# Two orders of work changed in a two-layer attention and expert kernel: weight splits in the last stage, statistics and masks in the first

### What does this kernel compute?

```python
x = x + tanh(g_xattn[0]) * L0_xattn(layernorm(x), ctx, ...)   # top 2 of the allowed sets (itok), softmax, mix of ctx rows
x = x + tanh(g_ffn[0])   * L0_ffn(layernorm(x), ...)          # 32 experts, top 6, at most 192 rows each, plus a shared one
x = x + tanh(g_xattn[1]) * L1_xattn(layernorm(x), ctx, ctx)   # 16 heads, causal mask
x = x + tanh(g_ffn[1])   * L1_ffn(layernorm(x), ...)          # 8 experts, top 2, inner width 352, plus a shared one
# L1_ffn, one expert: silu(x @ gw) * (x @ uw) @ dw, weighted by the router
```

### What does the change do?

In the fourth stage DVE makes both low parts of the next tile's weights before it copies the inner rows; before, the copy stood between them. At the start of the stage the first gate weights are split before the first rows' parts, on ACT and on DVE, with waits of their own. In the first stage DVE takes the first two blocks' statistics ahead of the masks and of the first mean, and on PE the query product and the first block's turnings stand ahead of the mean products. The numbers of idle matmuls (`rest`) change in the first stage, later ones are renumbered, and 14 are added at the end of the third.

```diff
 # first stage, the orders of PE and DVE (cut)
-PE_1 = "rest.0 qbias rest.1 mean.0 rest.2 flip.0.0 mean.1 flip.0.1 query flip.0.2 flip.0.3 rest.3 flip.1.0 rest.4 flip.1.1 match.0 ...
+PE_1 = "rest.0 qbias rest.1 query flip.0.0 flip.0.1 rest.2 flip.0.2 rest.3 flip.0.3 rest.4 mean.0 rest.5 flip.1.0 mean.1 flip.1.1 match.0 ...
-DVE_1 = "bqb mask1 mask2 stat.0.0 stat.0.1 stat.0.2 stat.0.3 eps.0 means.0 rsq.0 stat.1.0 stat.1.1 stat.1.2 stat.1.3 eps.1 stat.2.0 rsq.1 ...
+DVE_1 = "bqb stat.0.0 stat.0.1 stat.0.2 stat.0.3 eps.0 rsq.0 stat.1.0 stat.1.1 stat.1.2 stat.1.3 eps.1 mask1 mask2 means.0 stat.2.0 rsq.1 ...
-PE_3 = "rest.34 gates.0 ... down3.3.3 rest.40 turnl1"
+PE_3 = "rest.35 gates.0 ... down3.3.3 rest.41 turnl1 rest.42"
 RESTS = [
     (14, 0, None, None),
-    (14, 0, None, None),
-    (9, 0, None, None),
+    (13, 0, None, None),
     (3, 2, None, None),
-    (3, 3, None, None),
+    (3, 2, None, None),
+    (14, 2, None, None),
+    (12, 2, None, None),
     (2, 4, None, None),
-    (2, 4, None, None),
-    (2, 5, None, None),
+    (4, 4, None, None),
+    (4, 5, None, None),
     (2, 5, None, None),
...
     (4, 5, ('pt', 3), None),
+    (14, 5, ('pt', 3), None),
 ]
...
-        act4 = "turnt.0 wht.0.0 wht.0.1 " + words(lambda n: f"silut.{n} " + (f"turnt.{n + 1} wht.{n + 1}.0 wht.{n + 1}.1 " if n + 1 < NT else "") + (f"yt.{n - 1}" if n else ""), NT) + f" yt.{NT - 1}"
-        dve4 = "turnt.0 wlt.0.0 wlt.0.1 " + words(lambda n: (f"turnt.{n + 1} " if n + 1 < NT else "") + f"mult.{n} " + (f"wlt.{n + 1}.0 " if n + 1 < NT else "") + f"flipt.{n} " + (f"wlt.{n + 1}.1" if n + 1 < NT else ""), NT)
+        act4 = "wht.0.0 turnt.0 wht.0.1 " + words(lambda n: f"silut.{n} " + (f"turnt.{n + 1} wht.{n + 1}.0 wht.{n + 1}.1 " if n + 1 < NT else "") + (f"yt.{n - 1}" if n else ""), NT) + f" yt.{NT - 1}"
+        dve4 = "wlt.0.0 turnt.0 wlt.0.1 " + words(lambda n: (f"turnt.{n + 1} " if n + 1 < NT else "") + f"mult.{n} " + (f"wlt.{n + 1}.0 wlt.{n + 1}.1 " if n + 1 < NT else "") + f"flipt.{n}", NT)
...
                 elif kind == "wht":
-                    if b == 0:
+                    if b == 0 and j == 0:
                         e.wait_ge(l_w1, 64)
+                        e.wait_ge(s_dve, dv("slots"))
+                        e.wait_ge(s_pe, pe("down3", 3, 3))
+                    elif b == 0:
                         e.wait_ge(s_pe, pe_end3)
                         e.wait_ge(s_dve, dve_end3)
                         e.wait_ge(l_o[0], 128)
```

More of the change, by code:

```diff
@@ L55, in constants @@
     return c, l1
-PE_1 = "rest.0 qbias rest.1 mean.0 rest.2 flip.0.0 mean.1 flip.0.1 query flip.0.2 flip.0.3 rest.3 flip.1.0 rest.4 flip.1.1 match.0 flip.1.2 flip.1.3 matcht.0 rest.5 match.1 rest.6 matcht.1 flip.2.0 rest.7 wturn.0 rest.8 mix.0.0 mix.0.1 mean.2 flip.2.1 rest.9 flip.2.2 flip.2.3 wturn.1 mix.0.2 mix.0.3 match.2 mix.1.0 mix.1.1 mean.3 matcht.2 mix.1.2 rest.10 flipb.0.0 rest.11 flipb.0.1 mix.1.3 rest.12 flipb.0.2 rest.13 wturn.2 flipb.0.3 rest.14 mix.2.0 route.0 rest.15 routet.0 mix.2.1 mix.2.2 flip.3.0 rest.16 flipb.1.0 mix.2.3 rest.17 flipb.1.1 rest.18 count.0 flipb.1.2 rest.19 flipb.1.3 rest.20 route.1 flip.3.1 flip.3.2 routet.1 rest.21 flip.3.3 rest.22 list.0 match.3 upp.0.0 matcht.3 count.1 gate.0.0 flipb.2.0 rest.23 flipb.2.1 rest.24 flipb.2.2 gate.0.1 upp.0.1 flipb.2.3 rest.25 route.2 down1.0.0 wturn.3 routet.2 rest.26 mix.3.0 mix.3.1 list.1 mix.3.2 mix.3.3 upp.1.0 rest.27 gate.1.0 down1.0.1 flipb.3.0 flipb.3.1 rest.28 count.2 flipb.3.2 rest.29 flipb.3.3 rest.30 route.3 upp.1.1 routet.3 upp.2.0 gate.1.1 list.2 down1.0.2 gate.2.0 rest.31 down1.1.0 count.3 down1.1.1 upp.2.1 gate.2.1 down1.0.3 down1.1.2 list.3 rest.32 down1.1.3 rest.33 down1.2.0 down1.2.1 down1.2.2 turn.0 down1.2.3"
@@ new lines @@
+PE_1 = "rest.0 qbias rest.1 query flip.0.0 flip.0.1 rest.2 flip.0.2 rest.3 flip.0.3 rest.4 mean.0 rest.5 flip.1.0 mean.1 flip.1.1 match.0 flip.1.2 flip.1.3 matcht.0 rest.6 match.1 rest.7 matcht.1 flip.2.0 rest.8 wturn.0 rest.9 mix.0.0 mix.0.1 mean.2 flip.2.1 rest.10 flip.2.2 flip.2.3 wturn.1 mix.0.2 mix.0.3 match.2 mix.1.0 mix.1.1 mean.3 matcht.2 mix.1.2 rest.11 flipb.0.0 rest.12 flipb.0.1 mix.1.3 rest.13 flipb.0.2 rest.14 wturn.2 flipb.0.3 rest.15 mix.2.0 route.0 rest.16 routet.0 mix.2.1 mix.2.2 flip.3.0 rest.17 flipb.1.0 mix.2.3 rest.18 flipb.1.1 rest.19 count.0 flipb.1.2 rest.20 flipb.1.3 rest.21 route.1 flip.3.1 flip.3.2 routet.1 rest.22 flip.3.3 rest.23 list.0 match.3 upp.0.0 matcht.3 count.1 gate.0.0 flipb.2.0 rest.24 flipb.2.1 rest.25 flipb.2.2 gate.0.1 upp.0.1 flipb.2.3 rest.26 route.2 down1.0.0 wturn.3 routet.2 rest.27 mix.3.0 mix.3.1 list.1 mix.3.2 mix.3.3 upp.1.0 rest.28 gate.1.0 down1.0.1 flipb.3.0 flipb.3.1 rest.29 count.2 flipb.3.2 rest.30 flipb.3.3 rest.31 route.3 upp.1.1 routet.3 upp.2.0 gate.1.1 list.2 down1.0.2 gate.2.0 rest.32 down1.1.0 count.3 down1.1.1 upp.2.1 gate.2.1 down1.0.3 down1.1.2 list.3 rest.33 down1.1.3 rest.34 down1.2.0 down1.2.1 down1.2.2 turn.0 down1.2.3"
@@ L60 @@
 ACT_1 = "tanh rlog.0 norm.0.0 norm.0.1 turn1.0.0 norm.0.2 norm.0.3 turn1.0.1 rlog.1 msb turn1.0.2 norm.1.0 turn1.0.3 norm.1.1 turn1.1.0 turn1.1.1 rlog.2 norm.1.2 norm.1.3 matchc.0 turn1.1.2 turn1.1.3 norm.2.0 norm.2.1 pexp.0 matchc.1 wt.0 pexp.1 norm.2.2 norm.2.3 turn1.2.0 turn1.2.1 turn1.2.2 rlog.3 wt.1 turn1.2.3 matchc.2 rlogb.0 normb.0.0 normb.0.1 pexp.2 turn1b.0.0 turn1b.0.1 normb.0.2 normb.0.3 turn1b.0.2 wt.2 turn1b.0.3 rlogb.1 routec.0 soft1.0 norm.3.0 soft2.0 norm.3.1 normb.1.0 soft3.0 turn1b.1.0 normb.1.1 normb.1.2 turn1b.1.1 turn1b.1.2 normb.1.3 norm.3.2 turn1b.1.3 turn1.3.0 routec.1 turn1.3.1 soft1.1 norm.3.3 soft2.1 turn1.3.2 turn1.3.3 soft3.1 rlogb.2 matchc.3 normb.2.0 silu1.0.0 normb.2.1 normb.2.2 turn1b.2.0 turn1b.2.1 pexp.3 turn1b.2.2 silu1.0.1 normb.2.3 turn1b.2.3 routec.2 wt.3 soft1.2 soft2.2 rlogb.3 soft3.2 normb.3.0 normb.3.1 silu1.1.0 turn1b.3.0 normb.3.2 turn1b.3.1 normb.3.3 turn1b.3.2 turn1b.3.3 routec.3 soft1.3 soft2.3 soft3.3 silu1.1.1 silu1.2.0 silu1.2.1 turn.0"
-DVE_1 = "bqb mask1 mask2 stat.0.0 stat.0.1 stat.0.2 stat.0.3 eps.0 means.0 rsq.0 stat.1.0 stat.1.1 stat.1.2 stat.1.3 eps.1 stat.2.0 rsq.1 stat.2.1 stat.2.2 stat.2.3 eps.2 stat.3.0 stat.3.1 means.1 stat.3.2 stat.3.3 rsq.2 score.0 top.0 pdif.0 pair.0 score.1 top.1 xadd.0.0 pdif.1 pair.1 eps.3 statb.0.0 xadd.0.1 statb.0.1 xadd.0.2 xadd.0.3 means.2 statb.0.2 statb.0.3 epsb.0 xadd.1.0 xadd.1.1 rsqb.0 statb.1.0 xadd.1.2 score.2 top.2 pdif.2 means.3 pair.2 xadd.1.3 statb.1.1 statb.1.2 statb.1.3 epsb.1 xadd.2.0 rsq.3 rsqb.1 statb.2.0 plus1.0 relu.0 xadd.2.1 plus3.0 statb.2.1 root0.0 xadd.2.2 rank.0 statb.2.2 place.0 hot.0 plus1.1 relu.1 xadd.2.3 plus3.1 statb.2.3 root0.1 epsb.2 rank.1 lacc.0 rsqb.2 score.3 place.1 mul.0.0 top.3 pdif.3 hot.1 mul.0.1 pair.3 wts.0 accx.0.0 xadd.3.0 plus1.2 statb.3.0 xadd.3.1 statb.3.1 xadd.3.2 statb.3.2 relu.2 xadd.3.3 statb.3.3 epsb.3 lacc.1 plus3.2 rsqb.3 root0.2 rank.2 mul.1.0 place.2 hot.2 accx.0.1 plus1.3 wts.1 relu.3 plus3.3 wts.2 root0.3 lacc.2 rank.3 mul.1.1 accx.0.2 mul.2.0 accx.1.0 place.3 hot.3 wts.3 accx.0.3 accx.1.1 lacc.3 ids0 mul.2.1 accx.1.2 accx.2.0 accx.1.3 accx.2.1 accx.2.2 turn.0 accx.2.3"
@@ new lines @@
+DVE_1 = "bqb stat.0.0 stat.0.1 stat.0.2 stat.0.3 eps.0 rsq.0 stat.1.0 stat.1.1 stat.1.2 stat.1.3 eps.1 mask1 mask2 means.0 stat.2.0 rsq.1 stat.2.1 stat.2.2 stat.2.3 eps.2 stat.3.0 stat.3.1 means.1 stat.3.2 stat.3.3 rsq.2 score.0 top.0 pdif.0 pair.0 score.1 top.1 xadd.0.0 pdif.1 pair.1 eps.3 statb.0.0 xadd.0.1 statb.0.1 xadd.0.2 xadd.0.3 means.2 statb.0.2 statb.0.3 epsb.0 xadd.1.0 xadd.1.1 rsqb.0 statb.1.0 xadd.1.2 score.2 top.2 pdif.2 means.3 pair.2 xadd.1.3 statb.1.1 statb.1.2 statb.1.3 epsb.1 xadd.2.0 rsq.3 rsqb.1 statb.2.0 plus1.0 relu.0 xadd.2.1 plus3.0 statb.2.1 root0.0 xadd.2.2 rank.0 statb.2.2 place.0 hot.0 plus1.1 relu.1 xadd.2.3 plus3.1 statb.2.3 root0.1 epsb.2 rank.1 lacc.0 rsqb.2 score.3 place.1 mul.0.0 top.3 pdif.3 hot.1 mul.0.1 pair.3 wts.0 accx.0.0 xadd.3.0 plus1.2 statb.3.0 xadd.3.1 statb.3.1 xadd.3.2 statb.3.2 relu.2 xadd.3.3 statb.3.3 epsb.3 lacc.1 plus3.2 rsqb.3 root0.2 rank.2 mul.1.0 place.2 hot.2 accx.0.1 plus1.3 wts.1 relu.3 plus3.3 wts.2 root0.3 lacc.2 rank.3 mul.1.1 accx.0.2 mul.2.0 accx.1.0 place.3 hot.3 wts.3 accx.0.3 accx.1.1 lacc.3 ids0 mul.2.1 accx.1.2 accx.2.0 accx.1.3 accx.2.1 accx.2.2 turn.0 accx.2.3"
@@ L62 @@
 POOL_1 = "fetch.0 fetch.1"
 SP_1 = "acc2.1 acc2.0 hn.0.0 hn.0.1 acc2.2 acc2.3 hn.0.2 hn.1.0 hn.1.1 hn.2.0 hn.2.1 acc.3.0 acc.0.0 hn.3.0 hw.0 hn.0.3 hn.3.1 hn.2.2 hn.1.2 acc.0.1 hn.3.2 hn.1.3 hw.1 acc.3.1 hn.3.3 acc.3.2 acc.3.3 acc.0.2 hn.2.3 hw.3 hw.2 acc.1.0 acc.1.1 acc.0.3 acc.2.0 acc.2.1 acc.1.2 acc.1.3 acc.2.2 acc.2.3"
```

(2 more changed lines are left out.)

### What does the profiler show before the change?

How to read it: one execution, slowest core, us unless ns; L and a number is a source line. 1 busy time by engine, 2 the same in 40 slices (tenths; PEclk the granted TensorE clock), 3 DMA queues, 4 the chain that set the end, 5 groups by cost and what they waited for, 6 DMA issues and landing times.

```text
span 1144.9 us, 15165 instructions
## 1 busy us (share of the span) xinstructions
PE 1053.4 (92%) x5109; PEld 776.6 (68%) x5109; DVE 654.9 (57%) x1357; ACT 442.0 (39%) x609; POOL 318.5 (28%) x243
## 2 busy tenths in 40 slices
PE   4999999799999999997999999999499999999995
PEld 4656455688788889874767657475377777777773
DVE  3788888444345554435866566133366666666662
ACT  1545441133334443321343332110265555555552
POOL 0000000245455555640020022002134343443442
PEclk8999999999999999998999999899799999999998
DMA  9520012899999999848023042078323332333330
GB/s 315 200 102 19 19 67 85 296 280 257 321 270 273 262 272 263 225 69 298 17 32 116 10 47 24 32 313 286 137 50 58 63 67 56 69 60 65 66 60 9
DMA packets 57100, 158.40 MB, mean 138 GB/s; under 512 B 11795, under 2 KB 12307, under 8 KB 51616
## 3 DMA queue, kind: packets, MB, share of 16 engines
q1 hardware_dynamic: 32000, 90.11, 23.7%
q0 software_dynamic: 21056, 44.66, 20.2%
q10 hardware_dynamic: 3968, 22.66, 5.5%
HBM read 116.20 MB, written 45.80 MB: 142 GB/s over the span
## 4 chain that ended last, share of the span: by engine, by line
PE 58%; DVE 19%; DMA 9%; issue 4%; ACT 4%; DVEq 2%; POOL 1%; ACTq 1%; SPq 0%; POOLq 0%
PE pb L547 11%; PE pb L395 8%; DVE parts L1010 8%; PE pb L397 7%; PE pb L396 7%; PE pb L649 5%; PE pb L690 4%; DMA big<-hn_rows,big 4%; PE pb L498 3%; DVE inner L1022 2%; PE pb L466 2%; DVE big L1018 2%; PE pb L402 2%; DVEq L1448 2%; DVE big L1010 2%
## 5 line engine op out<-in xcount | busy, mean ns | idle before, releaser
L547 PE MATMUL pb<-big 128*128 128x192 f32 x1024 | 174.0, 329 | 7.4 <-DVE big L1022 6.1
L547 PEld LDWEIGHTS pb<-big 128*128 128x128 f32 x1024 | 168.9, 191 | 14.2 <-issue 11.8
L1010 DVE TENSOR_TENSOR parts<-w,parts 128x1408 fp32r<-128x1408 f32 x78 | 127.5, 1635 | 32.7 <-DVE big L1010 20.1
L1527 POOL DMA_INDIRECT out<-big x39 | 91.9, 2357 | 175.3 <-ACT big L990 169.9
L395 PE MATMUL pb<-bigr 128*128 128x512 f32 (+2 forms) x320 | 131.3, 410 | 1.3 <-DVE big L1014 0.9
L1500 POOL DMA_INDIRECT acc_rows<-big x64 | 93.9, 1467 | 123.3 <-ACT big L842 109.5
L395 PE MATMUL pb<-parts,turned 128*128 128x352 f32 x312 | 107.7, 345 | 21.2 <-DVE parts L1010 20.0
L1484 POOL DMA_INDIRECT big<-hn_rows,big x64 | 61.7, 964 | 234.2 <-DVE big L1018 207.7
L397 PE MATMUL pb<-bigr 128*128 128x512 f32 (+2 forms) x320 | 126.8, 396 | 0.0
L396 PE MATMUL pb<-bigr 128*128 128x512 f32 (+2 forms) x320 | 126.7, 396 | 0.0
L977 ACT ACTIVATE parts<-w 128x1408 fp32r x78 | 107.9, 1383 | 16.6 <-PE pb L397 10.0
(11 more groups left out here) (147 smaller groups left out, 1552.7 us busy)
## 6 DMA issues: line engine op xcount, KB each, us to landing
big<-in_we SPq DMA_DIRECT2D x32, 1024.0 KB, 8.3
rawr<-in_we SPq DMA_DIRECT2D x32, 512.0 KB, 5.1
w<-in_we ACTq DMA_DIRECT2D x1, 8704.0 KB, 33.5
hn_rows<-big SPq DMA_DIRECT2D x32, 256.0 KB, 2.4
big<-acc_rows SPq DMA_DIRECT2D x32, 256.0 KB, 4.2
acc_rows<-big SPq DMA_DIRECT2D x28, 256.0 KB, 2.6
w<-in_we ACTq DMA_DIRECT2D x1, 6528.0 KB, 28.4
big<-in_x SPq DMA_DIRECT2D x4, 1024.0 KB, 15.5
```

The costliest lines, as they stand in the source:

```text
L547: r = e.matmul(ps[:, m * CAP:(m + 1) * CAP], WR[b % 4][:, at_:at_ + 128], XT[b % 2][:, k, :], start=(k == 0), stop=(k == 3))
L1010: e.tensor_tensor(out_, x, y, op).then_inc(s_dve, c.up())
L1527: e.indirect_dma_start(OUT, bass.IndirectOffsetOnAxis(ap=IDI[:, b:b + 1], axis=0), YS1[b % 3], None, compute_op=ALU.add, bounds_check=2047 ...
```

### What were the times without the change?

| | us |
|---|---|
| median of 3 runs | 1150.91 (1148.37 to 1151.64) |
| the profiled execution's own time | 1146.67 |
| its span | 1144.9 |
| PE busy | 1053.4 (92%) |
| DVE busy | 654.9 (57%) |
| ACT busy | 442.0 (39%) |
| POOL busy | 318.5 (28%) |

### What did the forecast say?

The prediction took the fourth stage's loop through DVE's low part, about 7.6 us, hardly above PE's own 7.46, as what remains; 12 + 3 + 4 = 19 us off 1150.9 gave 1132 us, range 1123 to 1142.

### What happened to the run time?

Run time went down by 2.5%.

The change took the kernel from a median of 1149.68 us (4 runs of the comparison) to 1120.45 us (1118.56 to 1121.78): ratio 0.9745, 95% interval 0.9727 to 0.9763, that is 29 us faster. The forecast was 1132 us, with 1123 to 1142 as the range.

What follows compares the result with a forecast made beforehand.

Steps and rivals of the forecast that it cites:

- The mechanism: Fourth stage: up waits for its low part, made after DVE's wait and inner-row copies; up starts at 1012.97 instead of 1012.57.
- the loop that remains: Fourth stage: low part, gate, turning, up, product, address load, low part, about 7.6 us; 38 x 0.33 gives about 12 us.
- The bound that was to check it: Fourth stage: PE's own 7.46 us a tile, and its 14.8 us of waiting for low parts, bounds the gain.
- The start of the stage: Fourth stage's start: making the first gate weights' halves can mostly overlap the gather, 3 us off the path.
- The first stage's term: First stage: statistics start 6 to 10 us earlier, DVE's queue moves up at most about 6; 4 us should remain.
- The way to the other side: Late inner copy delays DVE's subtraction and down products, 0.2 us a tile; first stage loses its lead at a later transfer: 1156 us.

### Why the prediction had the direction and the causes right, and one size wrong

The kernel got 29 us faster (1149.68 to 1120.45), and 19 had been forecast. The main cause is the order of DVE's work in the fourth stage: with both low parts of the next weights ahead of the copy of the inner rows, and nothing else changed, the kernel took 1129.44 us, by its ratio to the kernel before 18.5 us less (14 to 23), and the tiles' spacing fell from 7.93 to 7.38 us; 38 x 0.55 = 21 us.

- **The mechanism was right.** The forecast said that the up product waits for its low part because the copy and its wait for PE stand before it. Before the change up started 0.09 to 0.11 us after its low part ended, in every steady tile; after it the low part is ready about 0.57 us before up, and up starts 0.36 us behind the turning's start. The waits for low parts that the profile shows behind the first gate product fell from 14.8 to 2.4 us.
- **The step that failed is the length of the loop that remains: about 7.6 us forecast, 7.36 in most tiles and 7.39 on average measured.** The forecast said that what remains is the loop low part, gate, turning, up, product, address load, low part, and took 12 us for the order from it; 20 to 21 were found in the spacing. That loop is indeed what remains: after the change the gate product starts 0.09 to 0.11 us after its low part ends in every steady tile. Measured, it is 1.62 for the low part, 0.11 until gate starts, 1.98 to the turning, 0.36 to up, 2.25 to the product, 0.52 for the product and 0.52 until the next low part (0.74 to 0.88 in four of 32 tiles): 7.36 us. The forecast's own terms add up to 7.45, not 7.6 (1.63 + 2.0 + 0.6 + 2.2 + 0.52 + 0.5). The rest is the turning, put in with the 0.6 us of its row: matmuls overlap, and the up product starts 0.36 us after the turning's start (1010.30 and 1010.66). With 7.45 the order would have come to 38 x 0.5 = 19 us and the sum to 26.
- **The bound that was to check it was none.** The forecast held that PE's own work is 7.46 us a tile and that 14.8 us of waiting bounds the gain. Both took busy time as work. Busy time also holds the tail of a matmul that nothing overlaps when a wait follows: before the change up started 1.00 us after the turning's start (1011.97 and 1012.97), 0.64 us later than it can, and the profile shows 0.40 of it as idle. Over the same 230 us PE was busy 219.01 us for 29.0 tiles before (7.55 each), and 229.33 us for 31.1 tiles after (7.37 each): 0.18 us a tile less for the same 37 matmuls, 39 x 0.18 = 7 us, which with the 14.8 us gives 22. (The forecast's 7.46 is 291.1 us over 39 tiles, but its stretch holds 1424 matmuls, 38.5 tiles.) By start times PE needs 7.17 us a tile at most: 6.92 from the gate product to the next turning of inner rows, with up 0.36 us behind its turning, and 0.25 from there to the next gate. The Trainium skill warns of busy time, in "Perfetto Trace Analysis", section "Identifying the Most-Contended Engine": the busy share of matmuls is no good measure of how near PE is to its limit, because matmuls are pipelined, and the arithmetic done against the peak and the busy share of weight loads are to be used instead. This case agrees: matmul busy time rose by 4.7% for 7.2% more matmuls, while the weight loads' busy time rose from 165.58 to 176.58 us, by 6.6%.
- **How much PE had to spare was tested.** Four idle matmuls ahead of each gate product, 0.90 us of PE's time a tile, made the kernel after 27.0 us slower and the kernel before only 3.7 us, and both then had tiles 8.07 us apart. That fits 0.76 us a tile to spare before (7.93 against 7.17) and 0.22 after (7.39 against 7.17). DVE's order held the tiles back before, and the loop through DVE's gate low part still does, but PE is close behind.
- **The start of the stage was sized right.** 3 us were forecast; alone, with the idle matmuls at the third stage's end, it brought 3.3 us (1.0 to 5.6). The forecast had left those idle matmuls out. In the traces the first gate product ran at 2.4 GHz for 2.0 us, where it had run at 1.2 GHz for 3.7 us; the matmuls also held up the first turning by about 1 us: it started 6.4 us after the turning of the lists (806.16 to 812.57), where in the kernel before it was 5.2 (806.69 to 811.91), and PE had no idle time in front of it. What each half is worth was not tried.
- **The first stage's term stays open between 0 and 9 us.** 4 were forecast. Alone it brought about 2 us (none to 4), and leaving it out of the full change cost about 6 (3 to 9); only 3 to 4 us fit both. The statistics did start 11 us earlier (10.10 against 21.09). At the first expert's product the lead is clear: 209.0, 210.9 and 211.3 in three traces with the new first stage, 212.6 to 214.1 in five with the old one, 3 us on average. At the third stage's first attention scores it no longer is: 565.6 to 570.9 with the new one, 567.0 to 571.0 with the old one, 2 us on average. From the pair of traces with 567.0 in both I first took the lead to be lost, which they can't show. The first stage's new numbers of idle matmuls count here too, and the forecast left them out: from 24 to 30 us PE's granted clock was 0.50 before and 1.00 after. What the orders and the idle matmuls are worth each was not tried.
- **The way to the other side did not come.** The feared cost was a late inner copy that delays DVE and the down products. The later copy delays nothing: it ends at 1010.97, and the down product that needs it starts at 1012.66.

The three parts, each measured alone, add up to 18.5 + 3.3 + 2 = 24 us, against 29 for the whole; the intervals taken together allow a gap of about 6 us. With the order at the 20.5 us that the spacing gives, and the first stage between 2 and 6 us, the sum is 26 to 30. That the parts help one another is not shown, nor ruled out.

### What carries over to other kernels?

When an engine works through a fixed list, put the steps that the busiest engine needs next first, and let a step that itself waits for that engine come after them. Size the gain from PE's start-to-start times in a stretch without waits, not from busy time or from durations of groups; count its instructions over a window before and after. To see what releases a step, compare its start with the end of what it needs: a distance that is the same in every tile (here 0.10 us) shows the bound, also where the trace shows no idle time. Filling matmuls are a cheap measure of the time to spare: the difference between what they cost in two kernels is the difference in spare time. They tell who bounds only if they are smaller than the time to spare.

### What was not expected of the hardware?

A matmul of 128x128 float32 against 128 columns is two instructions in the trace. Four of them took 0.82 us from the first one's start to the next product's at the full clock (1012.89 to 1013.71), and moved that product by 0.90 us, not 0.43. A wait in front of PE shows in its busy time as well as in its idle time: the tiles of the kernel before had 0.18 us more busy time each than those of the kernel after, and waits of about 0.2 us before each gate product of the kernel after show no idle time in most tiles. Even with the idle matmuls at the third stage's end PE fell to half clock once more in the kernel after, in the gate product of the second tile, behind waits of 0.67 and 1.50 us (granted clock 0.50 from 822.7 to 825.4): its groups of three started 0.88 us apart there (822.77, 823.65 and 824.53) and 0.48 us apart later.
